# Loops written out, and the scores of four 16-head attentions taken row group by row group

**Profile.** How to read it: one execution, slowest core, us unless ns; L and a number is a source line. 1 busy time by engine, 2 the same in 40 slices (tenths; PEclk the granted TensorE clock), 3 DMA queues, 4 the chain that set the end, 5 groups by cost and what they waited for, 6 DMA issues and landing times.

```text
span 1752.2 us, 34372 instructions
## 1 busy us (share of the span) xinstructions
PE 1346.0 (77%) x11577; PEld 1106.2 (63%) x11578; DVE 1019.5 (58%) x2735; ACT 649.5 (37%) x1315; POOL 351.3 (20%) x481
## 2 busy tenths in 40 slices
PE   4636247697999786979898779899977979998552
PEld 2525125476977564869776558787764778876442
DVE  6575886645269556461885655429746553596711
ACT  2525354432512543334135442441544425215121
POOL 2020202301034022010530320016102200340213
PEclk8556568898999897989998879899987898999576
DMA  8000012000000200000020000000200000002043
GB/s 280 13 13 12 18 72 97 1 1 1 1 1 9 97 2 1 1 1 1 1 95 11 2 1 1 1 1 1 103 3 1 1 1 1 1 2 97 13 125 79
DMA packets 39184, 51.21 MB, mean 29 GB/s; under 512 B 14105, under 2 KB 34785, under 8 KB 37473
## 3 DMA queue, kind: packets, MB, share of 16 engines
q1 hardware_dynamic: 37984, 46.86, 8.0%
q0 software_dynamic: 1024, 2.10, 0.4%
HBM read 40.56 MB, written 8.39 MB: 28 GB/s over the span
## 4 chain that ended last, share of the span: by engine, by line
issue 59%; PE 19%; DVE 11%; POOL 8%; DMA 1%; ACT 1%; POOLq 0%; DVEq 0%; SPq 0%; ACTq 0%
PE psum L412 16%; POOL rstd L1986 4%; PE psum L416 3%; POOL soft L2032 2%; DVE soft L1623 1%; POOL veps L1984 1%; POOL sorted_dram L2099 1%; POOL region_a L2102 1%; DVE region_b L1837 1%; DVE mx L1625 1%; DVE xn L1247 1%; DVE t_a L1826 1%; DMA y_sorted_dram<-region_a 1%; DVE rs L1850 1%; DVE t_b L1826 1%
## 5 line engine op out<-in xcount | busy, mean ns | idle before, releaser
L1984 POOL TENSOR_TENSOR veps<-mv,eps 128x2 f32<-128x2 f32 (+1 forms) x92 | 18.8, 205 | 918.5 <-DVE mv L1241 918.5
L416 PE MATMUL psum<-consts,xn 128*128 128x128 f32 x160 | 49.4, 392 | 161.2 <-DVE xn L1247 159.1
L412 PE MATMUL psum<-xnT,wd 128*128 128x256 f32 x608 | 167.1, 427 | 4.3 <-DVE soft L1623 4.3
L955 ACT ACTIVATE soft<-soft 128x512 f32<-128x512 f32 (+1 forms) x146 | 88.8, 608 | 193.5 <-POOL soft L2032 172.0
L416 PEld LDWEIGHTS psum<-consts,xn 128*128 128x128 f32 x160 | 25.6, 162 | 183.9 <-DVE xn L1247 144.2
L959 ACT ACTIVATE region_c<-psum,vecs 128x256 f32<-128x256 f32 x256 | 111.2, 475 | 81.2 <-PE psum L412 80.4
L2032 POOL TENSOR_TENSOR soft<-soft,mx 128x512 f32<-128x512 f32 x96 | 100.1, 1043 | 197.1 <-DVE mx L1625 197.1
L412 PEld LDWEIGHTS psum<-xnT,wd 128*128 128x128 f32 x608 | 122.7, 211 | 26.5 <-DVE soft L1623 7.5
L1642 DVE SCALAR_TENSOR_TENSOR xg<-psum,qT,xg 128x128 f32<-128x128 f32 x128 | 39.0, 346 | 164.2 <-PE psum L412 151.2
L412 PE MATMUL psum<-xnT,region_b 128*128 128x256 f32 x512 | 131.1, 403 | 0.0
L416 PE MATMUL psum<-consts,soft 128*128 128x128 f32 (+1 forms) x568 | 93.1, 291 | 42.0 <-DVE soft L1442 15.2
(11 more groups left out here) (348 smaller groups left out, 2685.9 us busy)
## 6 DMA issues: line engine op xcount, KB each, us to landing
region_b<-e2a_dram SPq DMA_DIRECT2D x4, 2048.0 KB, 8.1
region_b<-e2b_dram SPq DMA_DIRECT2D x4, 2048.0 KB, 12.6
wd<-wd_dram SPq DMA_DIRECT2D x1, 4454.0 KB, 24.2
region_b<-e_dram SPq DMA_DIRECT2D x1, 4096.0 KB, 12.5
sorted_dram<-hpad SPq DMA_DIRECT2D x1, 3072.0 KB, 13.2
region_c<-sorted_dram SPq DMA_DIRECT2D x12, 256.0 KB, 3.3
y_sorted_dram<-region_a SPq DMA_DIRECT2D x12, 256.0 KB, 3.3
region_a<-e1v_dram SPq DMA_DIRECT2D x1, 2048.0 KB, 7.9
```

Source lines behind the costliest of these rows:

```text
L412: return nc.tensor.matmul(o, l, r, start=start, stop=stop)
L416: return nc.tensor.transpose(o, i, ident[0:n, 0:n])
L955: own.did(nc.scalar.activation(o, i, f, **k), sig_)
L1984: own.did(G.tensor_tensor(W.veps[:, :], W.mv[:, :, 1], eps_c[:, 0:W.T], ALU.add))
```

**Old kernel.**

| | before |
|---|---|
| device time, median of 3 runs | 1756.86 us (1756.53 to 1759.48) |
| span of the profiled execution | 1752.2 us |
| its instructions | 34372 |
| PE / PEld busy | 1346.0 / 1106.2 us |
| DVE busy | 1019.5 us |
| ACT busy | 649.5 us |
| POOL busy | 351.3 us |
| share "issue" of the chain that ended last | 59% |

**Task.**

```python
# l1a: no softmax, a causal 0/1 mask and a decay
scores = jnp.einsum('bhqd,bhkd->bhqk', q, k)            # 16 heads, 8 features each
scores = scores * causal[None, None] * decay
# l1x, l1f, l3x: softmax over the keys
energy = jnp.einsum('nqhd,nkhd->nhqk', q, k)
attention = jax.nn.softmax(energy / np.sqrt(HEAD_DIM), axis=-1)
out = jnp.einsum('nhql,nlhd->nqhd', attention, v)
...
x = x + _L1_attn_ref(_layernorm(x, axis=-1), ...)
x = x + _L1_xattn_ref(_layernorm(x, axis=-1), ctx_1024, ctx_1024, ...)
x = x + _L1_ffn_ref(_layernorm(x, axis=-1), ...)
...
x = x + _L3_xattn_ref(ctx_1024, ctx_1024, _layernorm(x, axis=-1), ...)
```

**Modification.** All hardware loops (`Fori`) become Python loops, so each engine's program is straight, every semaphore is waited for at a constant, and all phases share one set of PSUM banks with its semaphores. In the four 16-head attentions `grouped4` and its masks go away: ScalarE writes the operand once into `qT`, and a score matmul contracts over the 32 rows of its row group only. Steps 0 and 1 are issued together, matmul by matmul in turn, into two banks, and so are steps 2 and 3.

```diff
@@ ScalarE
-            def grouped(own, g, key, scale, bias, s, W):
-                b = D_.take(act, g, key)
-                for i in range(4):
-                    ins = nc.scalar.activation(W.grouped4[i], b[:, 0:N2], ACT.Identity, scale=scale[:, i:i + 1],
-                                               **({"bias": bias[:, i:i + 1]} if bias is not None else {}))
-                    if i < 3:
-                        own.did(ins, sig(("d_rowgroup", s), 12))
-                D_.done(own, key, ins)
...
                 masked(D_, own, g, (t, "q"), bm1, W)
-                grouped(own, g, (t, "k"), C["rowgroup"], bg1, s, W)
+                evac(D_, own, g, (t, "k"), W.qT, N2, bias=C["b1k"])
...
@@ TensorE, l1x, l1f and l3x
             def softmax_heads(g, t, s, W):
-                def scores(i):
-                    b = D_.claim(pe, g, (t, "s", i), "dve")
-                    wait_grouped(g, (t, "q"), s, i)
+                def scores(first):
+
+                    D_.wait_read(pe, g, (t, "q"))
                     for tt in range(2):
                         for e in range(2):
                             q = 2 * tt + e
-                            ins = mm(b[64 * e:64 * e + 64, 256 * tt:256 * tt + 256], seq(W.grouped4[i], q),
-                                     W.mT[:, :, SEQ * q:SEQ * q + SEQ])
-                    D_.fill((t, "s", i), ins)
+                            for i in (first, first + 1):
+                                if q == 0:
+                                    D_.claim(pe, g, (t, "s", i), "dve")
+                                b = D_.bank(g, (t, "s", i))
+                                r = slice(32 * i, 32 * i + 32)
+                                ins = mm(b[64 * e:64 * e + 64, 256 * tt:256 * tt + 256], seq(W.qT, q)[r, :],
+                                         W.mT[r, :, SEQ * q:SEQ * q + SEQ])
+                                if tt and e:
+                                    D_.fill(g, (t, "s", i), ins)
...
                 for n in range(7):
                     if 2 <= n < 6:
                         probs_turn(n - 2)
-                    if n < 4:
+                    if n in (0, 2):
                         scores(n)
...
@@ TensorE, l1a
                 for n in range(5):
-                    if n < 4:
-                        b = D_.claim(pe, g, (t, "s", n), "dve")
-                        wait_grouped(g, (t, "k"), s, n)
-                        for q in range(4):
-                            for e in range(2):
-                                o = SEQ * q
-                                ins = mm(b[64 * e:64 * e + 64, P * q:P * q + P], W.grouped4[n][:, o:o + SEQ],
-                                         W.mT[:, e:4:2, o:o + SEQ])
-                        D_.fill((t, "s", n), ins)
                     if n >= 1:
                         i = n - 1
                         D_.wait_read(pe, g, (t, "s", i))
                         mix(g, t, W, i, lambda tt, p, e: W.probsT[:, i % 2, P * (2 * tt + e) + 64 * p:P * (2 * tt + e) + 64 * p + 64])
+                    if n in (0, 2):
+                        D_.wait_read(pe, g, (t, "k"))
+                        for q in range(4):
+                            for e in range(2):
+                                o = SEQ * q
+                                for i in (n, n + 1):
+                                    if q == 0 and e == 0:
+                                        D_.claim(pe, g, (t, "s", i), "dve")
+                                    b = D_.bank(g, (t, "s", i))
+                                    r = slice(32 * i, 32 * i + 32)
+                                    ins = mm(b[64 * e:64 * e + 64, P * q:P * q + P], W.qT[r, o:o + SEQ],
+                                             W.mT[r, e:4:2, o:o + SEQ])
+                                    if q == 3 and e:
+                                        D_.fill(g, (t, "s", i), ins)
                     yield
...
@@ VectorE, softmax_heads
                 for n in range(7):
                     if n < 4:
+                        if n >= 2:
+                            D_.take(dve, g, (t, "pT", n - 2))
                         soft_step(own, g, (t, "s", n), s, n % 2, W.soft[:, n % 2, :].rearrange("p (t h k) -> p t h k", t=2, h=4),
                                   mask, W)
...
@@ every engine, phases A, D and E
-            with nc.tensor.Fori(0, GROUPS) as g:
+            for g in range(GROUPS):
                 take_turns(*(program_d(g, s, HALF[s]) for s in range(HALVES)))
```

More of the change, by code:

```diff
@@ L164, in __init__, with stream @@
         self.next, self.claims = 0, [None] * BANKS
-        self.fill_no, self.read_no, self.slot, self.reader = {}, {}, {}, {}
-        self.counts = {"act": 0, "dve": 0}
+        self.fill_no, self.read_no, self.place, self.reader = {}, {}, {}, {}
+        self.counts = {"act": [0] * len(act_read), "dve": [0] * len(dve_read)}
+    def stream(self, key):
+        return key[0][1] if isinstance(key, tuple) and isinstance(key[0], tuple) else 0
     def claim(self, pe, g, key, reader):
@@ L172, in claim, with bank, fill, done @@
         if before is not None:
-            self.wait_read(pe, g, before)
-        self.claims[self.next] = key
-        self.slot[key] = self.next
+            self.wait_read(pe, *before)
+        self.claims[self.next] = g, key
+        self.place[g, key] = self.next
         self.next = (self.next + 1) % BANKS
[L177 to L185, removed]
+        self.reader[g, key] = reader
+        return self.bank(g, key)
+    def bank(self, g, key):
+        return self.psum[:, self.place[g, key], :]
+    def fill(self, g, key, ins):
+        reader, n = self.reader[g, key], self.stream(key)
+        self.counts[reader][n] += 1
+        self.read_no[g, key] = (reader, self.counts[reader][n])
         self.filled.made += 1
+        self.fill_no[g, key] = self.filled.made
         ins.then_inc(self.filled.sem, 1)
     def wait_read(self, eng, g, key):
-        reader, k = self.read_no[key]
-        eng.wait_ge(self.read[reader].sem, self.read[reader].at(g, k))
+        reader, k = self.read_no[g, key]
+        eng.wait_ge(self.read[reader][self.stream(key)].sem, k)
     def take(self, eng, g, key):
[L195 to L203, removed]
+        eng.wait_ge(self.filled.sem, self.fill_no[g, key])
+        return self.bank(g, key)
+    def done(self, own, g, key, ins):
+        reader, k = self.read_no[g, key]
+        own.did(ins, self.read[reader][self.stream(key)])
+        assert self.read[reader][self.stream(key)].made == k, (g, key, k)
 def build(nc, io, out, stop=99):
@@ L374, in build @@
         x_out = out.rearrange("b s d -> (b s) d").rearrange("(t p) d -> p t d", p=P)
-        def banks(phase, uses, act, dve):
-            return Banks(sig(phase + "_psum_filled", uses), sig(phase + "_psum_read_by_act", act),
-                         sig(phase + "_psum_read_by_dve", dve), psum)
         def bc(ap, shape):
             return ap.to_broadcast(shape)
-        S_, A_, B_, C_, D_ = (banks("setup", 9, 0, 9), banks("a", 27 * A_GROUPS, 17 * A_GROUPS, 10 * A_GROUPS), banks("b", 9 * GROUPS, 5 * GROUPS, 4 * GROUPS),
-                              banks("c", GROUPS, 0, GROUPS), banks("d", *D_BANKS))
-        R_, E_ = banks("r", 21, 8, 13), banks("e", 3 * QPP, 2 * QPP, QPP)
+        S_ = A_ = B_ = C_ = D_ = R_ = E_ = Banks(
+            sig("psum_filled", 0), [sig("psum%d_read_by_act" % i, 0) for i in range(HALVES)],
+            [sig("psum%d_read_by_dve" % i, 0) for i in range(HALVES)], psum)
         def loaded(name, n=1):
@@ L429, in turn @@
                     ins = tr(b[:, P * j:P * j + P], src_j)
-                B.fill(key, ins)
+                B.fill(g, key, ins)
             def norm_turn(B, g, key, xn_sig, n, W):
@@ L440, in full @@
                 b = B.claim(pe, g, key, reader)
-                B.fill(key, mm(b[:, 0:rhs.shape[1]], w, rhs))
+                B.fill(g, key, mm(b[:, 0:rhs.shape[1]], w, rhs))
             def token_rows(B, g, key, lhs, rhs, n, reader="dve"):
@@ L453, in _ @@
             b = S_.claim(pe, 0, "ct", "dve")
-            S_.fill("ct", mm(b[:, 0:TILES], C["tri_bd"], C["fside"]))
+            S_.fill(0, "ct", mm(b[:, 0:TILES], C["tri_bd"], C["fside"]))
             for i in range(2):
@@ L463, in _ @@
                     ins = tr(b[:, FF0C * c:FF0C * c + FF0C], w[:, c, :])
-                S_.fill(("wT", i), ins)
+                S_.fill(0, ("wT", i), ins)
             b = S_.claim(pe, 0, ("wT", 2), "dve")
@@ L485, in single_head @@
                     ins = mm(b[:, P * j:P * j + P], tile(W.qT, j), tile(W.kT, j))
-                B.fill((t, "s"), ins)
+                B.fill(g, (t, "s"), ins)
                 yield
@@ L495, in single_head @@
                     ins = mm(b[:, P * j:P * j + P], W.probsT[:, 0, P * j:P * j + P], W.v_tm[:, j, :])
-                B.fill((t, "o"), ins)
+                B.fill(g, (t, "o"), ins)
             def program_a(g, s, W):
@@ L520, in head_scores @@
```

(104 more changed lines are left out.)

138 lines of the change are left out of this document (58 added, 80 removed).

**After the run.** Slower: a run takes 2.4% more time than it did.

The changed kernel takes 1802.94 us (median of 4 runs, 1800.62 to 1804.18) against 1758.17 us before. The ratio is 1.0245, with a 95% interval from 1.0227 to 1.0262: it is 45 us slower where 46 us faster was forecast.

A forecast was written before the change was run, and what follows sets the result against it. It took phase D to be bound by no single engine but by hand-overs between dependent stages. Savings of 14 (edges), 20 (copies), 8 (scores) and 4 (constant waits) sum to 46 us, from 1756.9 to about 1711 us, range 1680 to 1738.

The forecast's parts named there:

- the scores' shorter time: Softmax attentions: score steps on two row groups at once save 0.5 us in each of 16 attentions, about 8 us.
- The concurrency: Score steps on TensorE: if two row groups run at once, they take some 60% of the old time.
- The loop edges: Ends of loop iterations in D, A and E: straight code drops nearly all the idle 3.01 us, about 14 us.
- constant waits: Semaphore waits at constants throughout the kernel may give a few us more, about 4 us.
- The copies: Dropping ScalarE's first-half copies shortens VectorE's second-half score wait by 1.2 us, 4 attentions of 4 iterations: about 20 us.
- The other side: Strongest way to a slower kernel: added waits and program fetches against 46 us saved, 1776 us; chance of slower 0.04.
- row groups that do not run at once: VectorE's first step waits for two interleaved steps, costing 1.08 us in each of 32 half attentions, 35 us.
- fetching longer programs: Four-times longer programs, fetched afresh, stall at every stage, costing another 30 us.

**Why the prediction was wrong.**

- **The main cause is TensorE's clock.** The change lets the granted clock fall to its half level in the three softmax attentions: in the third iteration it was 0.88, 0.76 and 0.93 there before and 0.52, 0.58 and 0.60 after. Transposes and mixes, which the change does not touch, then take 1.11 and 1.05 us in place of 0.66 and 0.65, and in the second half of each of these sections VectorE has nothing left but to wait for TensorE: that wait grew from 53.7 to 102.4 us over the twelve sections, out of +20.1, +17.4 and +26.6 us in all. With the old scores and straight programs the kernel took 1732.0 us at a mean clock of 0.844; with the new scores 1802.9 us at 0.769. Of these 71 us, 68 came back when whole-array matmuls kept the clock up (1734.5 us).
- **What lets it fall is that fewer rows of the array work.** A score matmul over 32 rows works in a quarter of the rows, and two row groups at once finish two steps in 1.09 us, leaving 2.53 us idle in l1x. That much idle time is not needed: in l1f the clock fell behind 1.66 us of it, and with 32 rows one step at a time it fell behind 1.60 us and the kernel took 1872.4 us, while 1.61 us among 128-row scores did no harm. Longer idle time with 128-row scores was not tried, but filling it decides: with three throwaway matmuls over 128 rows in it the changed kernel took 1734.5 us, with the same three over 32 rows 1807.4 us, its clock falling in l1f while TensorE was busy without a break (in l1x it held in three iterations of four).
- **What the skill says of it.** The Trainium skill ("TensorE: Matmul & The Clock Gate", Part 1, What's actually happening) says that the gate is set by how busy TensorE has been recently. The runs agree in so far as work put into an idle time brought the clock back, and they go further: with 32 rows the clock fell although the profile shows TensorE busy 4.00 of 4.00 us. In the changed kernel, too, a stretch of transposes and small mixes stayed at 0.50 from 651 to 663 us though TensorE was busy all the time; before the change the same kinds of instructions ran at 1.00 there (651 to 655 us).
- **The step that failed** is the one that took the scores' shorter time as a gain of 8 us, and every other TensorE duration as unchanged. The concurrency itself was foreseen (two row groups in about 60% of the old time; measured 1.09 us for two steps of 1.08 us, 50%). At the lower clock a pair took 1.98 us, four transposes 1.11 us in place of 0.66, and the new scores cost 71 us instead. What was missing is the question of what the lost work had been doing: with the zero-padded 128-row matmuls the full clock lasted into a tail of transposes and mixes that bounds the section.
- **The loop edges** were put at 14 us, and constant waits at another 4. D's idle 3.01 us at each edge vanished; straight programs alone measured 25 us: D's three edges gave 10.0 us, D began 6.3 us earlier, and the rest lies in small gains over all stages. No run separates the constant waits.
- **The copies** were put at 20 us: VectorE's wait of 1.58 us for the second half's first scores was to lose 1.2 us in each of 16 attentions. In l1f of the second iteration it lost 1.26 us (to 0.32), but only the eight runs of l1a and l1f had such a wait; in l1x and l3x it was under 0.1 us before the change, so the eight together lost 8.8 us. Nor did that shorten the kernel: with the clock kept by the 128-row fill, the new scores came to 1734.5 us, no better than the 1732.0 us of the old ones. In the third iteration l1x, l1f and l3x summed to 89.8 us with the fill and to 92.9 us with the old scores: about 3 us in an iteration that kept its clock, where copies and scores had been counted at 7 (28 over four); the second iteration lost 8.
- **The other side** was named with 1776 us, but by row groups that do not run at once and by fetching longer programs. Neither happened: row groups did run at once, and straight programs were the gain.
- **l1a** shows the condition. Its clock fell as well, from 0.90 to 0.68 in the third iteration, and its length hardly moved (93.6 to 95.5 us over four). There TensorE was busy 19.8 of 23.4 us before and 21.4 of 23.6 us after: it had some slack, and the paired steps made up for much of the lower clock. With 32 rows one step at a time, at a clock of 0.66, it was busy 27.7 us and the stage took 29.9.

**What to carry to other kernels.**

Before TensorE's work is cut, by fewer rows or by packing, look at the granted clock of the stage and at what follows the cut work: if a tail of transposes and small matmuls bounds the stage, the padded matmuls may be what keeps the clock; here the wait for the tail went from 53.7 to 102.4 us without them. Change loops and matmul shapes in separate steps; here a gain of 25 us was hidden under a loss of 71. Where a stage is short of array work, a few whole-array matmuls in an idle gap can be tried as a test of the cause. And before a wait seen once is multiplied by the number of stages, look for it in each of them.

**What the runs showed that was not expected.**

- TensorE can be busy without a break and drop to half its clock: with matmuls over 32 rows the granted clock fell to 0.50 with 4.00 us busy in 4.00, behind an idle time of 0.64 us.
- 36 useless matmuls, 38.4 us of TensorE's time, made a kernel 68 us faster (1802.9 to 1734.5 us).
- Contracting over 32 rows in place of 128, one step at a time in the order of the old kernel, cost 140 us (1732.0 to 1872.4), although it had fewer activations to do.
- Issuing score steps in pairs with 128 rows cost 48 us (1732.0 to 1779.7 us), at a clock of 0.83 in place of 0.844.
